# A recommender tower on one core: gathers by field, full-batch picks, strided splits, a new order on every engine, and zero matmuls between TensorE's early steps

### What is the reference?

```python
e = jnp.stack([tbl_0[ids[:, 0]], ..., tbl_38[ids[:, 38]]], axis=1)      # 512 x 39 x 64
s = jnp.sum(e, axis=-1)                                                 # 512 x 39
z = s[:, _ROW] * s[:, _COL]                                             # 512 x 741, all pairs
h = jnp.concatenate([z, dense_ctx], axis=1)                             # 512 x 757
h = jnp.maximum(h @ W_top1 + b_top1, 0.0)                               # W_top1 757 x 512
h = jnp.maximum(h @ W_top2 + b_top2, 0.0)                               # W_top2 512 x 256
y = h @ W_top3                                                          # W_top3 256 x 1
```

### What does the change do?

Pairs are grouped into six chunks of up to 128, and five of them are picked for all 512 rows at once; only the last chunk, which holds the last three big fields, is taken in parts of 256, 128 and 128. The gathers go field by field (four fields, then three, then three), not tile by tile. A group's table is loaded in two transfers in place of up to eight; the index list is the first transfer of the sync engine. The splits keep fp32 sums and read their upper halves as bf16 through a stride, so each takes two operations in place of four. Both stacks are rows of one tensor, so one matmul selects a factor. Selection has one pair of banks in place of two in turn. All sums of the big rows are on VectorE. Layer 2 gets its bias from a one-row matmul and works in one bank. `keep_clock` goes; `warm` puts one or two matmuls of zeros behind each early step. The order on every engine is new.

```diff
-RANGES = [(0, 256), (256, 384), (384, 512)]
-FINISH = [(0, 256), (256, 512)]
-SNAP_AFTER = [3, 5, 6, 7]
-PICKS = [(0, 0, 256), (0, 256, 512), (1, 0, 256), (2, 256, 512), (3, 0, 256), (2, 0, 256), (4, 0, 256),
-         (3, 256, 384), (1, 256, 384), (3, 384, 512), (1, 384, 512), (5, 0, 256), (4, 256, 512), (5, 256, 512)]
-PIECES = [2, 2, 1, 2, 2, 2, 2, 2]
+B_AT = 96
+SNAP_AFTER = [3, 4, 5, 7]
+EARLY, LATE = 4, 3
+FIRST, SECOND, THIRD, FOURTH, FIFTH, LATE_B = range(6)
+PICKS = [(FIRST, 0, 512), (SECOND, 0, 512), (THIRD, 0, 512), (FOURTH, 0, 512), (FIFTH, 0, 512),
+         (LATE_B, 0, 256), (LATE_B, 256, 384), (LATE_B, 384, 512)]
+FINISH = [(0, 256), (256, 384), (384, 512)]
...
+    (first, mixed0), (second, mixed1), (third, mixed2), (fourth, mixed3) = map(pairs_of, range(len(SNAP_AFTER)))
+    mid, late = range(EARLY, nb - LATE), range(nb - LATE, nb)
+    second = mixed0 + mixed1 + [(("b", i), ("b", j)) for j in range(EARLY) for i in range(j)] + second
+    third = second[P:] + third + mixed2
+    rest = third[P:] + mixed3
+    rest += [(("s", i), ("b", j)) for i in range(ns) for j in mid] + [(("b", i), ("b", j)) for j in mid for i in range(j)]
+    last = [(("s", i), ("b", j)) for i in range(ns) for j in late] + [(("b", i), ("b", j)) for j in late for i in range(j)]
+    fourth += rest
+    chunks = [first, second[:P], third[:P], fourth[:P], fourth[P:], last]
+    assert all(len(c) <= P for c in chunks)
+    needs = [0, 1, 2, 3, 3, 3]
...
+        TURNS = [(0, TILES, 0, EARLY), (0, TILES, EARLY, MID)] + [(t, t + 1, MID, NBIG) for t in range(TILES)]
...
-            def load_table(g):
-                for h in (0, 1):
-                    for f in fields_of(g, h):
-                        for q in range(PIECES[g]):
-                            a, b = ((col0[f] * PIECES[g] + (q + e) * cols[f]) * D // PIECES[g] for e in (0, 1))
-                            sp.dma_start(table[:, a:b], tables[:, a:b]).then_inc(table_in[g][h], 16)
+            def load_table(g, h):
+                fields = fields_of(g, h)
+                a, b = col0[fields[0]] * D, col0[fields[-1] + 1] * D
+                sp.dma_start(table[:, a:b], tables[:, a:b]).then_inc(table_in[g][h], 16)
...
+            sp.dma_start(idx[:, :], idx_big).then_inc(idx_in, 16)
+            load_table(0, 0)
+            sp.dma_start(pattern[:, :], pattern_c).then_inc(pattern_in, 16)
+            load_table(0, 1)
             sp.dma_start(ids_s[:, 1, :], ids_small[:, 1, :]).then_inc(ids_in[1], 16)
+            load_table(1, 0)
+            load_table(1, 1)
+            sp.dma_start(add_cols[:, :], add_c).then_inc(add_in, 16)
+            load_table(2, 0)
+            load_table(2, 1)
+            load_table(3, 0)
+            load_table(3, 1)
+            load_table(4, 0)
+            load_table(4, 1)
+            sp.dma_start(select[:, :, :, :], select_c).then_inc(select_in, 16)
+            load_w1(FIRST)
+            load_dense(FIRST)
+            load_table(5, 0)
+            load_table(5, 1)
+            load_w1(SECOND)
+            load_table(6, 0)
+            load_table(6, 1)
+            load_table(7, 0)
+            load_table(7, 1)
+            load_w1(THIRD)
...
+            for f in range(EARLY):
+                for t in range(TILES):
+                    gather(t, f, gathered_early)
+            for f in range(EARLY, MID):
+                for t in range(TILES):
+                    gather(t, f, gathered_mid)
             for t in range(TILES):
+                for f in range(MID, NBIG):
+                    gather(t, f, gathered_late[t])
...
             def split_sums(g, step):
 
                 f0, n, c = groups[g]
-                s = row_sum[:, col0[f0]:col0[f0 + n]].rearrange("p (f c) -> p f c", c=c)
-                part = [parts[:, f0:f0 + n, k * CMAX:k * CMAX + c] for k in range(PARTS)]
-                r = rest[:, g % 2, 0:n * c].rearrange("p (f c) -> p f c", c=c)
+                whole, rest, last = (parts[:, f0:f0 + n, k * CMAX:k * CMAX + c] for k in range(PARTS))
                 if step == 0:
                     dve.wait_ge(rows_summed, 2 * g + 2)
-                    if g == 0:
-                        dve.wait_ge(parts_zeroed, 1)
-                    nc.vector.tensor_copy(part[0], s).then_inc(high_made, 1)
-                elif step == 1:
-                    dve.wait_ge(high_made, g + 1)
-                    nc.vector.tensor_tensor(r, s, part[0], ALU.subtract).then_inc(rest_made, 1)
-                elif step == 2:
+                    nc.vector.tensor_tensor(rest, whole, top(whole), ALU.subtract).then_inc(rest_made, 1)
+                else:
                     dve.wait_ge(rest_made, g + 1)
-                    nc.vector.tensor_copy(part[1], r).then_inc(mid_made, 1)
-                else:
-                    dve.wait_ge(mid_made, g + 1)
-                    nc.vector.tensor_tensor(part[2], r, part[1], ALU.subtract).then_inc(parts_made, 1)
+                    nc.vector.tensor_tensor(last, rest, top(rest), ALU.subtract).then_inc(parts_made, 1)
...
+            def sum_big(r):
+                t0, t1, f0, f1 = TURNS[r]
+                landed = gathered_early if r == 0 else gathered_mid if r == 1 else gathered_late[t0]
+                dve.wait_ge(landed, 16 * (t1 - t0) * (f1 - f0))
+                if r == 0:
+                    dve.wait_ge(parts_b_zeroed, 1)
+                else:
+                    dve.wait_ge(big_turned, r)
+                nc.vector.tensor_reduce(parts_b[:, t0:t1, 0, f0:f1], rows_b[:, t0:t1, f0:f1, :],
+                                        AX.X, ALU.add).then_inc(big_summed, 1)
...
             sum_rows(3, 1)
+            mask_picked(2)
+            sum_rows(4, 0)
             split_sums(3, 0)
             split_sums(3, 1)
+            sum_rows(4, 1)
             mask_picked(3)
+            split_sums(4, 0)
+            split_sums(4, 1)
+            sum_big(0)
+            sum_rows(5, 0)
+            split_big(0, 0)
+            split_big(0, 1)
+            mask_picked(4)
             multiply(0)
+            sum_rows(5, 1)
+            sum_rows(6, 0)
+            split_sums(5, 0)
+            split_sums(5, 1)
             multiply(1)
+            sum_rows(6, 1)
             mask_picked(5)
+            sum_rows(7, 0)
             split_sums(6, 0)
             split_sums(6, 1)
             sum_rows(7, 1)
             mask_picked(6)
+            split_sums(7, 0)
+            split_sums(7, 1)
+            multiply(2)
+            mask_picked(7)
+            sum_big(1)
+            split_big(1, 0)
+            split_big(1, 1)
+            multiply(3)
             sum_big(2)
+            split_big(2, 0)
+            split_big(2, 1)
+            multiply(4)
+            sum_big(3)
+            split_big(3, 0)
+            split_big(3, 1)
+            multiply(5)
+            sum_big(4)
+            split_big(4, 0)
+            split_big(4, 1)
             multiply(6)
+            sum_big(5)
+            split_big(5, 0)
+            split_big(5, 1)
+            finish(0)
+            finish(1)
             multiply(7)
+            finish(2)
+            finish(3)
...
+            def warm(n):
                 for _ in range(n):
+                    nc.tensor.matmul(SEL_A[:, :], zeros[:, 0:P], zeros[:, :], start=True, stop=True)
...
             def select_pairs(k):
...
                 m, s = len(chunks[c]), needs[c]
                 pe.wait_ge(snapped, s + 1)
                 if with_big[c]:
-                    pe.wait_ge(big_stacked, sum(1 for _, end in RANGES if end <= b))
+                    pe.wait_ge(big_stacked, turns_before(k))
                 if k == 0:
                     pe.wait_ge(select_in, 16)
-                elif k == 1:
-                    pe.wait_ge(col_copied, NG)
                 else:
-                    pe.wait_ge(z_made, k - 1)
-                for side, to in enumerate(factors(k)):
-                    mine = [kind for kind in "sb" if (c, side, kind) in uses]
-                    for kind in mine:
-                        src = stack_s[:, s, a:b] if kind == "s" else stack_b[:, a:b]
-                        i = nc.tensor.matmul(to[0:m], selector(c, side, kind, m), src,
-                                             start=kind == mine[0], stop=kind == mine[-1])
+                    pe.wait_ge(z_made, k)
+                if k == 1:
+                    pe.wait_ge(big_stacked, 2)
+                rows_k = KALL if with_big[c] else KS
+                for side, to in enumerate((SEL_A, SEL_B)):
+                    i = nc.tensor.matmul(to[0:m, a:b], select[0:rows_k, c, side, 0:m], stack[0:rows_k, s, a:b],
+                                         start=True, stop=True)
                 i.then_inc(selected, 1)
...
+            def bias_layer2(t):
 
                 if t == 0:
+                    pe.wait_ge(b2_in, 16)
+                    pe.wait_ge(ones_made, 1)
+                    pe.wait_ge(masked_made, NG)
+                else:
+                    pe.wait_ge(y_made, t)
```

(213 more changed lines are left out.)

451 lines of the change are left out of this document (168 added, 283 removed).

### What does the profiler show before the change?

How to read it: one execution, slowest core, us unless ns; L and a number is a source line. 1 busy time by engine, 2 the same in 40 slices (tenths; PEclk the granted TensorE clock), 3 DMA queues, 4 the chain that set the end, 5 groups by cost and what they waited for, 6 DMA issues and landing times.

```text
span 81.4 us, 1030 instructions
## 1 busy us (share of the span) xinstructions
PE 66.5 (82%) x298; PEld 35.8 (44%) x298; DVE 45.0 (55%) x105; ACT 35.2 (43%) x93; POOL 38.2 (47%) x44
## 2 busy tenths in 40 slices
PE   0005778999999995299999999999999999999910
PEld 0001111211212231157833756855697878888800
DVE  2078579698991213959962989968311402034440
ACT  0324999998699550059103250033221381800000
POOL 1087867877778778677787787740000000000000
PEclk9999999999999999956999999999999999999999
DMA  1799999999999999999999410110000000000000
GB/s 30 212 292 326 334 341 321 339 382 381 315 276 215 219 330 343 336 338 339 294 319 388 135 44 16 32 30 2 0 0 8 0 0 0 0 0 0 0 0 1
DMA packets 11790, 14.12 MB, mean 173 GB/s; under 512 B 2467, under 2 KB 9123, under 8 KB 11786
## 3 DMA queue, kind: packets, MB, share of 16 engines
q1 hardware_dynamic: 9850, 12.44, 47.9%
q0 software_dynamic: 1280, 1.31, 6.9%
q10 hardware_dynamic: 656, 0.32, 1.7%
HBM read 14.06 MB, written 0.00 MB: 173 GB/s over the span
## 4 chain that ended last, share of the span: by engine, by line
PE 53%; SPq 21%; DMA 15%; issue 4%; DVE 2%; DVEq 0%
PE bank L714 28%; SPq L259 17%; DMA table<-in_small_tables 15%; PE bank L731 9%; PE bank L684 7%; PE bank L640 3%; PE bank L664 2%; PE bank L651 2%; PE bank L638 2%; PE bank L635 1%; DVE masked L478 1%; SPq L271 1%; SPq L270 1%; PE bank L694 1%; DVE h L516 1%
## 5 line engine op out<-in xcount | busy, mean ns | idle before, releaser
L302 POOL DMA_INDIRECT rows_b<-in_big_table,idx x40 | 38.0, 950 | 15.5 <-issue 11.9
L714 PE MATMUL bank<-z,w_s 128*128 128x256 f32 (+2 forms) x112 | 24.5, 362 | 0.0
L448 DVE TENSOR_REDUCE row_sum<-table 128x20 f32<-128x1280 f32 (+3 forms) x16 | 20.2, 1273 | 4.8 <-DMA table<-in_small_tables 4.6
L714 PEld LDWEIGHTS bank<-z,w_s 128*128 128x128 f32 (+1 forms) x112 | 18.8, 194 | 3.3 <-issue 0.5
L319 ACT ACTIVATE onehot<-bank 128x1024 bf16<-128x1024 f32 (+1 forms) x15 | 14.6, 1016 | 3.8 <-PE bank L614 3.8
L614 PE MATMUL bank<-bit_b,pattern 32*128 32x512 bf16 x29 | 8.0, 603 | 8.6 <-DMA pattern<-in_pattern 6.6
L485 DVE TENSOR_TENSOR z<-factor,bank 128x256 f32<-128x256 f32 (+3 forms) x14 | 5.4, 384 | 11.6 <-ACT factor L339 11.5
L635 PE MATMUL bank<-bit_b,ident 128*128 128x512 bf16 x26 | 9.5, 483 | 0.0
L339 ACT COPY factor<-bank 128x256 f32<-128x256 f32 (+3 forms) x14 | 4.8, 342 | 8.2 <-PE bank L684 8.0
L478 DVE TENSOR_TENSOR masked<-bank,col_mask 128x512 bf16<-128x512 f32 (+2 forms) x8 | 5.5, 687 | 4.8 <-PE bank L651 4.7
L614 PEld LDWEIGHTS bank<-bit_b,pattern 32*128 32x128 bf16 x29 | 1.4, 99 | 15.2 <-ACT onehot L319 7.7
(11 more groups left out here) (38 smaller groups left out, 41.4 us busy)
## 6 DMA issues: line engine op xcount, KB each, us to landing
table<-in_small_tables SPq DMA_DIRECT2D x30, 160.0 KB, 5.2
table<-in_small_tables SPq DMA_DIRECT2D x20, 128.0 KB, 3.5
w_s<-in_w SPq DMA_DIRECT2D x6, 256.0 KB, 7.7
table<-in_small_tables SPq DMA_DIRECT2D x4, 320.0 KB, 5.2
rows_b<-in_big_table,idx POOLq DMA_INDIRECT x40, 4.6
ids_s<-in_ids_small SPq DMA_DIRECT2D x2, 256.0 KB, 3.9
w_s<-in_w SPq DMA_DIRECT2D x1, 512.0 KB
select<-in_select SPq DMA_DIRECT2D x1, 348.0 KB
```

Source lines behind the costliest of these rows:

```text
L302: nc.gpsimd.indirect_dma_start(rows_b[:, t, f, :], None, big_tables[f], bass.IndirectOffsetOnAxis(ap=idx[:, k:k + 1], axis=0)).then_inc(ga ...
L448: nc.vector.tensor_reduce(row_sum[:, a:b], src, AX.X, ALU.add).then_inc(rows_summed, 1)
L714: w = nc.tensor.matmul(low[n][:, a:b], w1_s[0:rows_c, c, n * P:(n + 1) * P], z[0:rows_c, c, a:b], start=k == 0, stop=k in last_pick, skip_ ...
```

### How long did it take before?

| what | before |
|---|---|
| time, median of 3 runs (lowest to highest) | 83.04 us (82.85 to 84.11) |
| the profiled execution: time / span of its trace | 83.19 us / 81.4 us |
| TensorE matmuls busy | 66.5 us (82%) |
| VectorE busy | 45.0 us (55%) |
| ScalarE busy | 35.2 us (43%) |
| GpSimd busy | 38.2 us (47%) |
| DMA moved | 14.12 MB in 11,790 packets |

### Faster or slower?

Slower: a run takes 6.1% more time than it did.

The changed kernel takes 87.78 us (median of 4 executions, 87.42 to 88.00); the kernel before, on the same chip, 82.94 us (82.23 to 84.11). The ratio is 1.061, 95% interval 1.052 to 1.069: slower by 6%. Three of the edited kernels further down ran in two groups of times, 3 to 6 us apart at a full granted clock, and their traces are of the longer ones; so all times are listed.

A forecast was written before the change was run, and what follows sets the result against it. The prediction took TensorE to bound the time from about 37 us to the end, with table transfers ahead of that. Savings of 4.9 + 2.8 + 1.3 + 0.4 less 1.9 and 0.6 took 6.9 from 83.0: 76.1 us, range 72.3 to 80.5.

The forecast's parts named there:

- The rival that was named: Before layer 1: tables no earlier, TensorE idles, its clock falls to 0.5 and 0.6; about 85.5 us, slower given 0.07.
- The two terms that were let cancel: Before the first multiply: 3 to 4 us more VectorE sums, against tables landing some microseconds earlier through 16 transfers, not 54.
- old clock matmuls out: TensorE's part of the path: matmuls that only keep the clock leave, 6% of 81.4 us, saving 4.9 us.
- selects: Selecting factors on TensorE: sixteen selects in place of some fifty small ones, 5.7 to an estimated 2.9 us, saving 2.8.
- layer 1: Layer 1 on TensorE: same columns in longer matmuls, an estimated 1.3 us saved in all.
- bias by matmul: Bias on TensorE: four matmuls of 256 columns come, 0.47 us each, adding 1.9 us.
- turns: TensorE's part of the path: eight more turns come, adding an estimated 0.6 us.
- layer 2: Layer 2 on TensorE, 9% of the chain before; the sum booked no change to it beyond the bias matmuls.
- VectorE at the end: VectorE's end of the kernel loses one step, saving 0.4 us.

### Why was the prediction wrong?

The prediction was 76.1 us, range 72.3 to 80.5, and 85% for faster; the change made the kernel 6% slower, 87.78 us.

**The step that failed: a sum with no term for the new zero matmuls.** The prediction took 4.9 us off for the old clock-keeping matmuls that go, and booked nothing, and gave no reason, for the 55 zero matmuls that come. They stand in TensorE's queue behind nearly every early step, and the engine takes its instructions in order, so what follows in the queue waits for them: 23.6% of the 86.1 us chain, 20.3 us. ScalarE's copies, which had set the pace of that part, wait for TensorE (13.1 us in place of 3.8). This is the main cause, and it was shown: with the zero matmuls alone left out, layer 1 starts at 34.99 us in place of 45.65 and the kernel takes 78.41 us, 0.946 of the time before (0.936 to 0.956); its four executions, 77.95 to 79.48 us, lie far from the changed kernel's four, 87.42 to 88.00. With only the last 16 of them it took 81.20 to 85.30 us, with all of them at a quarter of the columns 82.88 to 84.42 us.

That 78.41 us lies within the stated range does not bear out the rest of the sum. The sum has its 6.9 us from the first select on, and there the kernel without the zero matmuls is no quicker than the kernel before (43.6 us beside 43.2, of which TensorE's lower speed in layer 1 took 2.3); it gains because its first select comes 3.1 us earlier, in the part that the prediction let cancel.

**Why they are that dear.** Until about 31 us TensorE ran at its lower speed: 512 columns in about 0.43 us, 1.2 GHz, while between 9 and 31 us it was busy for 20.86 of 22.00 us. A step of two spread matmuls (0.54 us) and a pair of zeros (0.97 us) takes 1.50 us there, against the 1.02 us of the ScalarE copy that the spread feeds. Of the 20.3 us of zeros in the chain, 13.1 stand before 31.4 us. At the higher speed the same step takes 0.86 us (31.37 to 32.23), less than the copy, but TensorE stayed the engine that sets the pace: it was busy for 13.68 of the 14.60 us up to layer 1, and the chain holds the other 7.2 us of zeros there. Zeros of 128 columns show the same: such a step takes 0.87 us at the lower speed, and layer 1 still began at 39.40 us, 4.4 later than without zeros, as picks and adds carry zeros too and TensorE was busy for all of the 18.00 us from 13 to 31 us, ScalarE for 13.34. What an early rise of the speed would give back was not traced. The Trainium skill, page "TensorE: Matmul & The Clock Gate", section "Wait — 56ns, not 53.3ns?", gives 426.7 ns from start to start for 512 columns on a cold array; the trace agrees, with 0.43 us. The same page of the Trainium skill, section "Part 1: The HAM clock gate", says that the lower rate is the default and that matmul activity releases it; the release is in the trace at 31 us, though matmuls had filled nearly all of the 22 us before it. With operands of plus and minus one in place of zeros the speed rose between 29 and 30 us, after a start 1.3 us later, and three executions of four took 87.19 to 87.90 us; the fourth, not traced, took 82.36 us, still 2.9 us more than the longest without such matmuls. So the lower speed does not hang on the operands being zeros; whether they put the rise off by a microsecond or two, one trace of each cannot say.

**The rival that was named was the wrong one.** The prediction's way to the other side had TensorE idle before layer 1 and the clock falling, and 85.5 us. That its time was near is luck; the cause was the opposite: TensorE had too much to do. Without the zero matmuls the lower speed did reach layer 1, and it cost 2.3 us there, a small price beside the 10.7 us by which layer 1 started earlier.

**The two terms that were let cancel: they did not.** The prediction set earlier tables against 3 to 4 us of VectorE's sums ahead of the first multiply. The tables did come earlier: with sixteen long table transfers all queues moved 381 GB/s between 9 and 31 us, with 54 short ones 314, and VectorE's waits for tables fell from 4.6 to 1.2 us. In the changed kernel it bought nothing, as the masks that had stood behind a table now stood behind picks in TensorE's queue (one wait of 6.58 us). With the zero matmuls left out, VectorE summed the first half of the fifth group at 24.61 us without a wait, in place of 31.86 on its landing. The sums ahead of the first multiply cost nothing: it waited 0.61 us for ScalarE's copy in the changed kernel, 0.58 without the zero matmuls.

**VectorE's start: overlooked.** The sum of the first table stands ahead of the first bits, and the column numbers behind the second sum; the shift counts, too, that VectorE needs for the bits landed later (its first step after them at 6.41 us in place of 4.09). The first matmul came at 8.65 us in place of 6.62. With VectorE making the first bits ahead of the sum it came at 7.40 us, layer 1 at 42.74, and the traced execution took 85.02 us in place of 87.94. That order without any zero matmuls was not run.

**From the first select on: right in direction, too large.** The prediction set 6.9 us for this part with the old clock matmuls and the last VectorE step; by the chains of waits, followed back from the last instruction, it went from 43.2 us (35.30 to 78.45) to 40.5 (43.73 to 84.26), 2.7 us. Term by term:

| term | predicted, us | in the chain, us |
|---|---|---|
| old clock matmuls out | -4.9 | -3.7 (the rest ran before the first select) |
| selects | -2.8 | -3.0 (5.6 to 2.6) |
| layer 1 | -1.3 | -0.6 (23.0 to 22.4) |
| bias by matmul | +1.9 | +2.6 (3.0% of 86.1) |
| turns | +0.6 | +0.9 (0.5 to 1.4) |
| layer 2 | 0 | +0.8 (6.9 to 7.7) |
| VectorE at the end | -0.4 | 0 (one of two last steps goes, a read at 77.25 us comes onto the path) |

These sum to -3.0; ScalarE's first copy on the path (0.59 us) and short waits, less 0.3 us of picks and adds, make up the rest. The selects that go were 38 and not "some fifty"; their share of the chain was read rightly. The bias matmul was priced as one of a stream, 0.47 us, and took 0.62 to 0.69. Layer 2 has one bank for all four tiles, so each bias waits for VectorE's read of the tile before: at 77.23 us the chain goes through VectorE for 0.5 us, where four banks had let layer 2 run through in 6.9 us.

### What carries over to other kernels?

A filler matmul is free only where its engine would have waited. Compare the engine's step with the filler, at the speed that its own rows show at that moment, with the step of the engine that sets the pace: 1.50 against 1.02 us here turned the pacemaker into the one that waits. Then compare the busy time over the whole stretch: with the short filler the step was 0.87 us, but TensorE had no gap left in 18.00 us, and layer 1 came 4.4 us later. And in a change of many parts, price every instruction that comes as well as every one that goes: the parts without the zero matmuls were worth 4.5 us (78.41 against 82.91), the zero matmuls cost twice that.

### What was not expected of the hardware?

- The page's granted clock stood at full in all slices of the changed kernel while a pair of the same matmuls went from 1.03 to 0.60 us at 31 us. The column did not show this lower speed; the durations of one shape did. In the kernel before it did read 0.5 and 0.6 near 36 us, after VectorE had kept TensorE waiting for 2.28 us.
- The speed rose at 31 us though TensorE had been busy nearly all the time since 8.65 us, at about 28 us in the kernel before, at 29 to 30 us with operands of plus and minus one, at 27 us with the first matmul at 7.40 us (TensorE busy for 22.00 of the 22.00 us from 9 to 31), at about 29 us with both, at 37 us where the early zero matmuls were left out, and only within layer 1 where all were left out or shortened to 128 columns.
- A matmul of 128 columns at the lower speed cost a third of one of 512 (0.33 against 0.97 us for a pair).
